# A GNN and linear-attention layer on one core: the second FFN product from f16 parts turned by a DMA

## The diff under test

The second FFN product (14 matmuls of 512 columns per tile before and after) takes f16 operands. Its left side, 288 hidden values per row in a high and a low part, is split row-wise by ScalarE and VectorE and turned by one DMA transpose, in place of three f32 products with the identity on TensorE and a split behind them. Its right side, w2 and w_out, is no longer turned and split by TensorE, ScalarE and VectorE in the preparation, but scaled and split by GpSimd during pass 1 and turned by four DMAs. In pass 2 TensorE makes the second FFN product behind the first one, just ahead of its last eighth of mixing; ScalarE takes q's exponentials ahead of the second norm, and a's high part ahead of y's; GpSimd instead of VectorE subtracts the low part of x. Three buffers that shared memory get their own. Scale factors are moved accordingly (the factor `LN_SCALE` goes into the kept mean and variance, `o_inv` is applied in the last addition).

```diff
+    HK = (NEXP + 1) * HID
+    FFN_PARTS = ((0, 0), (0, 2), (1, 1), (1, 3), (2, 4), (3, 5), (4, 6))
+    FFN_LAST = 3 * HID
...
-        w2_hi = sb("w2_hi", [P, NGRP, D], F32R)
-        w2_lo = sb("w2_lo", [P, NGRP, D], F32R)
-        wo3 = sb("wo3", [3 * HID, D], F32R)
-        hwT_hi = sb("hwT_hi", [P, NGRP, P], F32R)
-        hwT_lo = sb("hwT_lo", [P, NGRP, P], F32R)
-        sh3T = sb("sh3T", [3 * HID, P], F32R)
+        wf = sb("wf", [P, 7, D], F16)
+        hT = sb("hT", [P, 5, P], F16)
+        hst = sb("hst", [P, 5 * P], F16)
+        hall = sb("hall", [P, HK + HID])
+        hs = hall[:, NEXP * HID:]
...
+                if t.base <= NEXP:
+                    e = t.base
+                    sp.wait_ge(job_done, 2 * C)
+                    sp.dma_start(w2cat[:, :, e * HID:(e + 1) * HID],
+                                 (w2[e] if e < NEXP else w_out).rearrange("(n p) h -> p n h", p=P)).then_inc(w2_loaded, 16)
+                if t.base - W2_FROM - 5 in W2_TURNS:
+                    k = W2_TURNS.index(t.base - W2_FROM - 5)
+                    r = slice(2 * k, min(2 * k + 2, 7))
+                    sp.wait_ge(w2_staged, k + 1)
+                    sp.dma_start_transpose(wf[:, r, :].rearrange("p r (n m) -> p (r n) m", m=P),
+                                           staging[k % 3][:, 0:(r.stop - r.start) * D]).then_inc(wf_loaded, 16)
...
+                if o.within(NT):
+                    wait(sp, ffn_done, count_of(o - 1, 2, 2))
+                    sp.wait_ge(h_lo, count_of(o, 1, 1))
+                    sp.dma_start_transpose(hT[:, :, :], hst[:, :]).then_inc(hT_loaded, 16)
...
+            def stage_w2(k):
+                def area(i, j):
+                    return staging[i % 3][:, j * D:(j + 1) * D].rearrange("p (n m) -> p n m", m=P)
+
+                w, third = w2cat, HK // 3
+                if k < 3:
+                    pool.wait_ge(w2_dve, W2_SCALE)
+                    cut = w[:, :, k * third:(k + 1) * third]
+                    pool.tensor_scalar(cut, cut, s_2, None, ALU.mult).then_inc(w2_scaled, 1)
+                elif k == 3:
+                    pool.wait_ge(w2_scaled, 3)
+                    pool.wait_ge(e_index, E_INDEXED)
+                    pool.tensor_copy(area(0, 0), w[:, :, 0:P])
+                elif k == 4:
+                    pool.tensor_copy(area(0, 1), w[:, :, P:2 * P]).then_inc(w2_staged, 1)
+                elif k == 5:
+                    pool.wait_ge(w2_staged, 1)
+                    pool.tensor_tensor(area(1, 0), w[:, :, 0:P], area(0, 0), ALU.subtract)
+                elif k == 6:
+                    pool.tensor_tensor(area(1, 1), w[:, :, P:2 * P], area(0, 1), ALU.subtract).then_inc(w2_staged, 1)
+                elif k == 7:
+                    pool.tensor_copy(area(2, 0)[:, :, 0:HID], w[:, :, 2 * P:HK])
+                elif k == 8:
+                    pool.tensor_copy(area(2, 0)[:, :, HID:P], w[:, :, 0:P - HID])
+                elif k == 9:
+                    pool.tensor_copy(area(2, 1), w[:, :, P - HID:2 * P - HID]).then_inc(w2_staged, 1)
+                else:
+                    a = area(3, 0)
+                    pool.wait_ge(wf_loaded, 16)
+                    pool.memset(a[:, :, 3 * HID:], 0.0)
+                    pool.tensor_copy(a[:, :, 0:2 * HID], w[:, :, 2 * P - HID:HK]).then_inc(w2_hi, 1)
+                    pool.wait_ge(w2_hi, 1)
+                    pool.tensor_tensor(a[:, :, 2 * HID:3 * HID], w[:, :, 2 * P:HK], a[:, :, HID:2 * HID],
+                                       ALU.subtract).then_inc(w2_staged, 1)
...
+                if (t + 2).within(NT):
+                    pool.wait_ge(x_hi, count_of(t + 2, 1, 1))
+                    pool.tensor_tensor(xs[:, 1, :], xn[:, :], xs[:, 0, :], ALU.subtract).then_inc(x_lo, 1)
...
+            def elu(n, h):
+
+                act.wait_ge(q_done, count_of(n, 2, h + 1))
+                e = phi[:, h * HALF:(h + 1) * HALF]
+                act.activation(e, bank(2 + h), ACT.Relu, scale=q_ninv).then_inc(q_chain, 1)
+                act.wait_ge(q_chain, count_of(n, 4, 2 * h + 1))
+                act.activation(e, e, ACT.Exp, scale=-1.0).then_inc(q_chain, 1)
+                act.wait_ge(q_chain, count_of(n, 4, 2 * h + 2))
+                act.activation(e, e, ACT.Copy, bias=-1.0).then_inc(qexp_done, 1)
+
...
+                if n.within(NT):
+                    wait(act, a_lo, count_of(t, 2, 2))
+                    elu(n, 0)
+                    elu(n, 1)
                 if p.within(NT):
                     act.wait_ge(rstd2_ready, count_of(p, 2, 2))
                     wait(act, n_lo, count_of(o, 1, 1))
                     act.wait_ge(xn2_ready, count_of(p, 1, 1))
                     wait(act, nT_loaded, count_of(p, 16, 0))
                     act.activation(ns[:, 0, :], xn2[:, :], ACT.Copy, scale=LN_SCALE).then_inc(n_hi, 1)
-                if n.within(NT):
-                    wait(act, a_lo, count_of(t, 2, 2))
-                    for h in range(2):
-
-                        act.wait_ge(q_done, count_of(n, 2, h + 1))
-                        e = phi[:, h * HALF:(h + 1) * HALF]
-                        act.activation(e, bank(2 + h), ACT.Relu, scale=q_ninv).then_inc(q_chain, 1)
-                        act.wait_ge(q_chain, count_of(n, 4, 2 * h + 1))
-                        act.activation(e, e, ACT.Exp, scale=-1.0).then_inc(q_chain, 1)
-                        act.wait_ge(q_chain, count_of(n, 4, 2 * h + 2))
-                        act.activation(e, e, ACT.Copy, bias=-1.0).then_inc(qexp_done, 1)
                 if o.within(NT):
-                    act.wait_ge(h_turned, count_of(o, 1, 1))
-                    wait(act, ffn_done, count_of(t - 3, 2, 2))
-                    act.activation(hwT_hi[:, :, :].rearrange("p c n -> p (c n)"), ps[:, 0, 0:2 * P], ACT.Copy)\
+                    act.wait_ge(gate_chain, count_of(o, GATE_N, GATE_N))
+                    wait(act, hT_loaded, count_of(o, 16, 0))
+                    act.activation(hst[:, 0:HK], hall[:, 0:HK], ACT.Copy, scale=s_h).then_inc(h_hi, 1)
+                    act.activation(hst[:, 2 * HK:2 * HK + HID], hall[:, NEXP * HID:HK], ACT.Copy, scale=s_h)\
                        .then_inc(h_hi, 1)
-                    act.activation(sh3T[:, :], ps[0:3 * HID, 0, 2 * P:3 * P], ACT.Copy).then_inc(h_hi, 1)
                 if f.within(NT):
                     normalise(f)
                     act.wait_ge(xn_ready, count_of(f, 1, 1))
                     wait(act, xT_loaded, count_of(f, 16, 0))
-                    act.activation(xs[:, 0, :], xn[:, :], ACT.Copy, scale=LN_SCALE).then_inc(x_hi, 1)
-                    act.wait_ge(y_ready, count_of(f, 1, 1))
-                    wait(act, yT_loaded[n.slot], n.turn * 16 + 16)
-                    act.activation(ys[:, 0, :], gin, ACT.Copy, scale=s_y).then_inc(y_hi, 1)
+                    act.activation(xs[:, 0, :], xn[:, :], ACT.Copy).then_inc(x_hi, 1)
...
+                if f.within(NT):
+                    act.wait_ge(y_ready, count_of(f, 1, 1))
+                    wait(act, yT_loaded[n.slot], n.turn * 16 + 16)
+                    act.activation(ys[:, 0, :], gin, ACT.Copy, scale=s_y).then_inc(y_hi, 1)
...
-                if last:
-                    pe.wait_ge(gate_chain, count_of(o, GATE_N, GATE_N))
-                    for g in range(NGRP):
-                        pe.transpose(ps[:, 0, g * P:(g + 1) * P],
-                                     hw[:, g * EPG:(g + 1) * EPG, :].rearrange("p e h -> p (e h)"), ident[:, :])
-                    pe.matmul(ps[0:3 * HID, 0, 2 * P:3 * P], sh3[:, :].bitcast(F32), ident[:, :],
-                              start=True, stop=True).then_inc(h_turned, 1)
                 if now:
-                    mix(t, 3)
-                    mix(t, 4)
-                if last:
-                    pe.wait_ge(h_hi, count_of(o, 2, 2))
-                    pe.wait_ge(h_lo, count_of(o, 1, 1))
-                    wait(pe, out_ready, count_of(t - 3, 2, 2))
-                    for h in range(2):
-                        cols = slice(h * HALF, (h + 1) * HALF)
-                        for g in range(NGRP):
-                            thrice(bank(6 + h), hwT_hi[:, g, :], hwT_lo[:, g, :], w2_hi[:, g, cols],
-                                   w2_lo[:, g, cols], g == 0, False)
-                        pe.matmul(bank(6 + h), sh3T[:, :], wo3[:, cols], start=False, stop=True)\
-                          .then_inc(ffn_done, 1)
-                if now:
-                    mix(t, 5)
+                    for k in range(3, 7):
+                        mix(t, k)
                 if post:
                     pe.wait_ge(nT_loaded, count_of(p, 16, 16))
                     for c in range(C):
                         mm = thrice(bank(1)[:, 0:FIN], nT[:, c, :], nT[:, C + c, :], fin_hi[:, c, :],
                                     fin_lo[:, c, :], c == 0, c == C - 1)
                     mm.then_inc(fin_done, 1)
+                if last:
+                    if t.base == 2:
```

(117 more changed lines are left out.)

## What the kernel has to compute

```python
xn = layernorm(x)                                  # x is [10000, 1024] f32
x = x + gnn(xn, edges, W, b) + mix(xn, Wq, Wk, Wv, Wo)
x = x + ffn(layernorm(x), w_in, w_out, w1, w2, wg, we, gb, eb)

def ffn(flat):                                     # hidden size 32, 8 experts, top 2
    shared = swiglu(flat @ w_in.T) @ w_out.T
    h = swiglu(flat @ w1.T)
    w_se = the two largest of 8 gated probabilities, zero elsewhere
    for e in range(8):
        routed = routed + h * w_se[:, e:e + 1] @ w2[e].T
    return shared + routed
```

## Baseline

| | |
|---|---|
| Time, median of 3 runs | 2747.89 us (2744.71 to 2749.3) |
| The profiled execution's own time | 2746.81 us |
| Its span | 2745.1 us |
| TensorE (PE) busy | 2634.8 us, 96% |
| VectorE (DVE) busy | 2278.0 us, 83% |
| ScalarE (ACT) busy | 1242.1 us, 45% |
| GpSimd (POOL) busy | 387.6 us, 14% |
| Mean granted TensorE clock | 0.983 |

### Profiler output for the unedited kernel

The page is one execution under the profiler, slowest core; times in us unless marked ns, Lnnn a source line. Parts: engine busy times, 40 slices in busy tenths (PEclk is TensorE's granted clock), DMA queues, the critical chain, the costliest instruction groups (busy, mean ns, idle before and its releaser), DMA issues.

```text
span 2745.1 us, 47754 instructions
## 1 busy us (share of the span) xinstructions
PE 2634.8 (96%) x18429; PEld 1602.4 (58%) x18429; DVE 2278.0 (83%) x5106; ACT 1242.1 (45%) x1742; POOL 387.6 (14%) x595
## 2 busy tenths in 40 slices
PE   5799999869999999999999999999999999999996
PEld 4698999835555555555555555555555555555554
DVE  6677788658888888888888888888888888888884
ACT  1477777644343443434343443434343443434341
POOL 2124444101010101011010101011010101011010
PEclk9799999979999999999999999999999999999998
DMA  9886566435656565665656566665657566666641
GB/s 294 323 310 169 156 169 168 140 79 137 142 128 154 122 149 129 147 134 136 143 127 154 122 149 126 150 135 135 146 124 154 122 149 129 146 131 139 147 94 47
DMA packets 736730, 408.56 MB, mean 149 GB/s; under 512 B 678702, under 2 KB 678702, under 8 KB 736376
## 3 DMA queue, kind: packets, MB, share of 16 engines
q1 hardware_dynamic: 720072, 342.59, 53.0%
q10 hardware_dynamic: 10672, 41.94, 3.8%
q0 software_dynamic: 5760, 20.97, 3.7%
HBM read 146.38 MB, written 93.39 MB: 87 GB/s over the span
## 4 chain that ended last, share of the span: by engine, by line
PE 89%; DVE 6%; ACT 2%; issue 1%; POOL 1%; DMA 1%; ACTq 0%; SPq 0%; DVEq 0%; POOLq 0%
PE ps L944 20%; PE ps L947 19%; PE ps L946 19%; PE ps L953 4%; PE ps L954 4%; PE ps L955 4%; PE ps L883 3%; PE ps L862 3%; PE ps L973 2%; PE ps L856 2%; PE ps L999 1%; DVE stats L1111 1%; PE ps L892 1%; PE ps L983 1%; PE ps L985 1%
## 5 line engine op out<-in xcount | busy, mean ns | idle before, releaser
L944 PE MATMUL ps<-w_hi,zreg 128*128 128x512 f16 x1264 | 482.4, 382 | 0.9 <-DMA zreg<-greg 0.9
L947 PE MATMUL ps<-w_hi,zreg 128*128 128x512 f16 x1264 | 480.6, 380 | 0.0
L946 PE MATMUL ps<-w_lo,zreg 128*128 128x512 f16 x1264 | 480.6, 380 | 0.0
L947 PE MATMUL ps<-mreg,zreg 128*128 128x512 f16 x1264 | 479.1, 379 | 0.0
L946 PE MATMUL ps<-mreg,zreg 128*128 128x512 f16 x1264 | 479.1, 379 | 0.0
L944 PE MATMUL ps<-mreg,zreg 128*128 128x512 f16 x1264 | 479.0, 379 | 0.0
L744 ACT ACTIVATE greg<-greg,sc 128x1024 f16<-128x1024 f32 x79 | 90.7, 1149 | 436.1 <-DVE greg L1401 436.1
L584 POOL TENSOR_TENSOR phi<-phi,z 128x1024 f32<-128x1024 f32 x79 | 151.2, 1914 | 856.3 <-DVE z L1390 856.3
L715 ACT ACTIVATE xn<-zreg,mv 128x1024 f32<-128x1024 f32 x79 | 98.0, 1241 | 333.2 <-POOL mv L580 333.2
L753 ACT ACTIVATE exb<-exb 128x73 f32<-128x73 f32 x79 | 21.0, 266 | 477.2 <-DVE exb L1318 477.2
L944 PEld LDWEIGHTS ps<-w_hi,zreg 128*128 128x128 f16 x1264 | 123.7, 98 | 157.2 <-issue 22.0
(11 more groups left out here) (276 smaller groups left out, 5576.7 us busy)
## 6 DMA issues: line engine op xcount, KB each, us to landing
xreg<-in_x_dram SPq DMA_DIRECT2D x156, 512.0 KB, 4.0
greg<-agg_rows SPq DMA_DIRECT2D x78, 512.0 KB, 5.0
out_dram<-zreg SPq DMA_DIRECT2D x78, 512.0 KB, 3.5
agg_rows<-zreg ACTq DMA_DIRECT2D x10, 2048.0 KB, 16.1
agg_rows<-zreg ACTq DMA_DIRECT2D x16, 1024.0 KB, 5.4
zreg<-in_L_gnn_W_dram SPq DMA_DIRECT2D x1, 4096.0 KB, 14.6
agg_rows<-zreg ACTq DMA_DIRECT2D x1, 4096.0 KB, 13.5
zreg<-in_L_mix_Wo_dram SPq DMA_DIRECT2D x2, 1536.0 KB, 7.6
```

The source lines that it names most:

```text
L944: pe.matmul(bank(4 + h), lhs[:, c, :], u_hi[:, c, cols], start=(quarter == 0 and c == 0), stop=False)
L946: pe.matmul(bank(4 + h), lhs[:, c, :], u_lo[:, c, cols], start=False, stop=False)
L947: mm = pe.matmul(bank(4 + h), lhs[:, C + c, :], u_hi[:, c, cols], start=False, stop=(quarter == 3 and c == C - 1))
```

## Timing with the edit

The kernel now needs 1.7% less time.

The changed kernel takes 2701.86 us (median of 4 runs, 2697.68 to 2704.66) against 2748.15 us before (4 runs); the ratio is 0.9832, 95% interval [0.9815, 0.9849]. The forecast was 2692 us.

What follows compares the result with a forecast made beforehand. The prediction took TensorE, never idle from 640 to about 2700 us, to bound the kernel, and summed 2748 - 57 (pass 2) - 8 (preparation) + 5 (w2 split) + 4 (end) = 2692 us, range 2678 to 2714.

Steps and rivals of the forecast that it cites:

- TensorE's two savings: Pass 2, per tile: 0.44 us of turning removed, fourteen f16 products 0.28 us shorter; together 0.72 us, 57 us over 79 tiles.
- ScalarE's new order and the later operands: Pass 2: xn2's high part 3.3 us later, VectorE waits some 2.3 us, nT lands 3 us ahead; all stays hidden.
- The way to the other side: Pass 2: delays add up, VectorE or late nT sets the tile, 27.1 us not 26.83; about 2770 us; slower 0.04.
- VectorE gives up the 1.22 us subtraction of x's low part: Pass 2: VectorE loses 1.22 us of subtraction and three small copies, though GpSimd slows it (0.75 to 1.56 us one step).
- Preparation, 8 us less: Preparation: without the products for w_out and w2, from 95.43 to about 104 us, an estimated 8 us less.
- Split of w2 in pass 1 by GpSimd and VectorE, 5 us more: Pass 1: GpSimd and VectorE split w2 there, an estimated 5 us more.
- End, 4 us more for the turns by DMA: Kernel's end: each DMA turn, unhidden, takes some 4 us against a tenth of that on TensorE; estimate 4 us more.
- pass 2's term: Pass 2: TensorE's savings of 0.72 us a tile, 57 us less over 79 tiles.

## Review

### Why the prediction was right, and where its steps were off

The main cause of the 46 us (2748.15 to 2701.86): in pass 2 TensorE is never idle, before and after, and the change takes 0.74 us a tile off it, 54.6 us over 74 tiles. Three f32 products with the identity are gone (0.44 us), and fourteen f32 products became f16 ones (3.30 to 3.03 us). With three such products put back, whose output nobody used, the tile grew from 26.11 to 26.55 us and the kernel to 2733.97 us. That shows that TensorE sets the tile of the changed kernel, and that the turning cost the 0.44 us that its rows show. The 0.27 us of the format are read from the traces; no run has it alone.

But less work on TensorE is not sufficient. With only the second FFN product changed, and ScalarE's order of pass 2 and the subtraction of x's low part left as before, the kernel took 2842.44 us, 95 more than before the change. The low part of h (the hidden values) now stands on VectorE ahead of q's maximum; in the old order VectorE waits there 2.33 us a tile for ScalarE, and 1.12 us for a's high part, which with 24.6 us of its own makes 28.1 us, more than TensorE's 26.1. The new order removes both waits and leaves one of 1.67 us. So the order made room for the gain. By itself it should gain nothing, as TensorE was never idle in pass 2 before the change; the kernel before with the new order alone was not run. With either half of the order undone in the changed kernel (the second norm ahead of q's exponentials, or y's high part ahead of a's) it took 2754.82 and 2752.78 us, one run each, the gain gone.

The steps of the prediction:

- TensorE's two savings, 0.44 us of turning and 0.28 us of f16 products a tile, 57 us over 79 tiles. Right: 0.74 us a tile was measured, 54.6 us over 74 of them; the first tiles and the last ones are set by chains, not by TensorE.
- ScalarE's new order and the later operands should stay hidden behind TensorE. Right for the change as a whole: VectorE's wait for n's high part came out at 1.67 us (2.3 forecast) and the turned operands nT and hT came in time. What the step did not see is how little room there was: it treated the order as a delay to be absorbed, where it was the condition of the gain. The way to the other side that it named, VectorE in TensorE's place, is what happens with only the second FFN product changed, at 28.1 us a tile and not the 27.1 it named.
- VectorE gives up the 1.22 us subtraction of x's low part, though GpSimd beside it slows it. The two cancel: VectorE is busy 46.66 us per 52.3 us, and 46.62 us with the subtraction back on VectorE, at 2699.78 us. In ScalarE's old order the move even costs: 2932.43 us with it, 2842.44 without. y's sum takes 2.43 us beside GpSimd's subtraction and 1.27 us alone. GpSimd's instruction runs from 1503.44 to 1506.02, y's sum starts at 1504.67; if it stood still for the 1.35 us between, it would take 2.62. The Trainium skill, "SBUF — State Buffer", section "SBUF: two separate sides", has it that VectorE and GpSimd share a pair of ports as an exclusive lock, which a VectorE instruction with two inputs in SBUF needs beside a GpSimd one that reads SBUF, and that whichever comes second blocks; the trace agrees within 0.2 us. The Trainium skill, "Perfetto Trace Analysis", section "Optimizing Scalar/DVE Operations", warns that moving work between these two might not help; here it did not.
- Preparation, 8 us less. Mis-sized: 12.8 us less. The products for w_out and w2, with the splits between them, took 9.6 us from 95.43 on, and the jobs ahead of them ended some 3 us earlier as well.
- Split of w2 in pass 1 by GpSimd and VectorE, 5 us more. This term was mis-sized most: 18.8 us. Some 10 us of it were no work at all but a wait that the step did not name. SyncE starts DMAs in its written order, and the turn of w2's second part stood there waiting for GpSimd while three loads of x were due; one then took 8.37 us to land. With the turns three tiles later the kernel took 2691.42 us, and pass 1 lost 8.8 us instead of 18.8. Read from the trace alone, without a run of its own: of the rest, some 2 us are VectorE's maximum over w2, and 4.7 us arise behind the first scatter of edges, 2.4 of them around GpSimd's scaling of w2 and 2.3 in products at a lower granted clock (0.50 from 202 to 206 us, 0.80 behind that), after 4.75 us in which TensorE had no work; where the last 2 us arise was not traced.
- End, 4 us more for the turns by DMA: 2.5 us more. There the turn of hT, 5 blocks of 128 columns, landed in 2.57 us and not in 4; nT's, with 16 blocks, took 4.35.
- The middle, not in the sum: 2.0 us more. 1.8 us of it are four groups of products over which the granted clock was lower: 0.73 instead of 1.00 over the last sums of pass 1 (2.70 us and 2.06), 0.50 instead of 0.56 and instead of 0.69 over two groups behind them (3.79 and 3.53, 1.03 and 0.77), and 0.94 instead of 0.98 over the mixing matrix's (14.65 and 14.02). Why it was lower was not tested.

In sum 57 + 8 - 5 - 4 = 56 us were forecast, and the profiled executions lie 54.6 + 1.4 + 12.8 - 18.8 - 2.0 - 2.5 = 45.5 us apart. The time lies in the range because pass 2's term was right. That it lies as near as 10 us is in part luck: the preparation gave 5 us more than forecast and pass 1 took 14 us more, and the two partly cancel.

### What to carry to other kernels

Before work is taken off an engine that is never idle, walk once round the next fullest engine and add its own work and each wait for a partner that stands in the same order: here 24.6 us and waits of 2.3 and 1.1 us, and it is the reordering that keeps this round below TensorE's 26.1 us. A DMA that waits for late data does not belong in an in-order queue ahead of loads that run only a few tiles ahead: here it cost 10 us, and started three tiles later, with 1.7 us of waiting left, the same DMA delayed no tile. Before an elementwise instruction is moved from VectorE to GpSimd, look at what VectorE will run beside it: here a sum with two operands in SBUF grew by 1.16 us, nearly as much as the 1.22 us that the move had saved.

### What the runs showed of the hardware

- Fourteen f32 products (fp32r operands, 512 columns) cost 3.30 us of TensorE at full clock, 0.23 us each and 0.30 for the first; fourteen f16 products cost 3.03 us. The format was worth 0.27 us a tile, less than the 0.44 us of turning.
- A DMA turn of 128 x 640 f16 values landed in 2.6 us at the end of the kernel, where nothing else was in flight, and in 3.1 us in pass 2 (median); one of 128 x 2048 in 4.4 us (median of xT's in pass 2; nT's at the end took 4.35).
- TensorE's last fourteen products ran at a granted clock of 0.64, after 11.5 us without work, and took 4.94 us instead of 3.03 (in the kernel before, 5.65 instead of 3.30); what is short in the middle of a kernel is longer at its end.
